# Turning a pair's row maxima one fill earlier, with logits and values one position sooner

### Which function is being tuned?

```python
x = x + 0.5 * ffn(layernorm(x))
x = x + attn(layernorm(x))
x = x + 0.5 * ffn(layernorm(x))
# attn, 16 heads of 8 numbers:
logits = einsum('bhid,bhjd->bhij', q, k) * dh ** (-0.5) + plucker_bias * plucker_scale
logits = where(causal, -inf, logits)
attn = softmax(logits, axis=-1)
out = einsum('bhij,bhjd->bhid', attn, v)
return out @ Wout + bout
```

### What was edited?

The turned maxima of a pair lie in the second fill of the next pair instead of the third. VectorE copies them out ahead of that fill's reductions, not behind them. The DMA that sends them on waits for the second fill to be freed, not the third. All positions of transposed logits and of values in the loop are one fill earlier.

```diff
         TILES = (0, 1, 3, 2)
-        LOGITS = {divmod(FILLS * (p + 2) + 3 + 2 * g, FILLS): (p, g) for p in range(NP) for g in range(3)}
-        VALUES = {divmod(FILLS * (2 * g + 4) + 4 + 2 * i, FILLS): (g, jt)
+        LOGITS = {divmod(FILLS * (p + 2) + 2 + 2 * g, FILLS): (p, g) for p in range(NP) for g in range(3)}
+        VALUES = {divmod(FILLS * (2 * g + 4) + 3 + 2 * i, FILLS): (g, jt)
                   for g in range(NG - 1) for i, jt in enumerate(TILES)}
...
-                sp.wait_ge(m_free, FILLS * (a + 1) + (3 if a < NP - 1 else 1))
+                sp.wait_ge(m_free, FILLS * (a + 1) + (2 if a < NP - 1 else 1))
...
                         m = filled()
+                        if part == 0 and hh == 1 and a:
+                            maxima_out(a - 1, m)
                         for t in ts:
                             last = row_max(a, hh, t, m, junk[(fills - 1) % 3])
-                        if part == 1 and hh == 0 and a:
-                            last = maxima_out(a - 1, m)
                         last.then_inc(m_free, 1)
...
-                if part == 1 and hh == 0 and a:
+                if part == 0 and hh == 1 and a:
                     last = maxima(a - 1, m)
                 last.then_inc(m_full, 1)
```

### Where does the old version spend its time?

How to read it: one execution, slowest core, us unless ns; L and a number is a source line. 1 busy time by engine, 2 the same in 40 slices (tenths; PEclk the granted TensorE clock), 3 DMA queues, 4 the chain that set the end, 5 groups by cost and what they waited for, 6 DMA issues and landing times.

```text
span 222.0 us, 3394 instructions; the slowest of 8 cores (217.5 to 222.0 us)
## 1 busy us (share of the span) xinstructions
PE 211.0 (95%) x1108; PEld 152.5 (69%) x1108; DVE 152.9 (69%) x417; ACT 145.9 (66%) x269; POOL 99.9 (45%) x127
## 2 busy tenths in 40 slices
PE   7898997999999999889999999999999999999994
PEld 2476785888888867457655445768687788888873
DVE  2937848577577888995899953635966767666681
ACT  2569875767767563785786788337966766866651
POOL 3151856976755826070043444100246765665420
PEclk9999999999999999996999999999999999999999
DMA  4992079847400000000000000540029720000001
GB/s 117 273 294 72 6 140 297 285 140 196 142 0 0 0 0 3 3 0 1 4 1 1 6 1 3 150 134 3 0 28 313 249 77 3 0 0 0 0 3 49
DMA packets 16354, 16.63 MB, mean 75 GB/s; under 512 B 1872, under 2 KB 10704, under 8 KB 16336
## 3 DMA queue, kind: packets, MB, share of 16 engines
q1 hardware_dynamic: 15776, 16.27, 25.0%
q10 hardware_dynamic: 560, 0.14, 0.3%
HBM read 16.07 MB, written 0.29 MB: 74 GB/s over the span
## 4 chain that ended last, share of the span: by engine, by line
PE 61%; DVE 16%; DMA 9%; ACT 8%; issue 3%; POOL 3%; DVEq 0%; ACTq 0%; POOLq 0%
PE psum L1144 13%; PE psum L1146 13%; PE psum L1145 13%; DMA shared<-cw_dram 6%; PE psum L1336 5%; PE psum L1306 4%; PE psum L1377 3%; PE psum L1359 3%; DVE psum L862 3%; ACT shared L615 2%; DVE qt L866 2%; DVE shared L898 2%; DMA x_sb<-in_L_attn_x 2%; PE psum L1259 1%; DMA cw_dram<-cw_rows 1%
## 5 line engine op out<-in xcount | busy, mean ns | idle before, releaser
L862 DVE TENSOR_TENSOR psum<-psum,shared 128x512 f32<-128x512 f32 x62 | 43.1, 698 | 31.8 <-ACT shared L615 31.5
L615 ACT ACTIVATE shared<-psum 128x512 f32<-128x512 f32 x62 | 37.0, 601 | 35.7 <-PE psum L1146 35.7
L1144 PE MATMUL psum<-xt_hi,w_hi 128*128 128x512 f32 x128 | 51.3, 401 | 1.8 <-ACT shared L615 1.2
L1146 PE MATMUL psum<-xt_hi,w_lo 128*128 128x512 f32 x128 | 50.7, 396 | 0.0
L1145 PE MATMUL psum<-xt_lo,w_hi 128*128 128x512 f32 x128 | 50.7, 396 | 0.0
L468 POOL TENSOR_TENSOR w_lo<-w_raw,w_hi 128x512 fp32r<-128x512 f32 x22 | 28.5, 1294 | 32.7 <-ACT w_hi L655 32.4
L866 DVE TENSOR_TENSOR qt<-psum,qt 128x512 fp32r<-128x512 f32 x62 | 42.2, 681 | 0.5 <-ACT qt L622 0.3
L622 ACT CAST qt<-psum 128x512 fp32r<-128x512 f32 x62 | 36.1, 585 | 2.7 <-DVE psum L862 2.6
L1144 PEld LDWEIGHTS psum<-xt_hi,w_hi 128*128 128x128 f32 x128 | 24.1, 188 | 9.4 <-ACT shared L615 2.0
L474 POOL TENSOR_TENSOR shared<-shared 128x512 f32<-128x512 f32 x14 | 18.1, 1293 | 26.0 <-DVE shared L898 25.9
L1146 PEld LDWEIGHTS psum<-xt_hi,w_lo 128*128 128x128 f32 x128 | 24.1, 188 | 5.7
(11 more groups left out here) (185 smaller groups left out, 288.6 us busy)
## 6 DMA issues: line engine op xcount, KB each, us to landing
shared<-cw_dram SPq DMA_DIRECT2D x16, 256.0 KB, 6.8
w_raw<-in_L_ffn_w_gate SPq DMA_DIRECT2D x8, 256.0 KB, 4.4
w_raw<-in_L_ffn_w_up SPq DMA_DIRECT2D x8, 256.0 KB, 5.3
w_raw<-in_L_ffn_w_down SPq DMA_DIRECT2D x8, 256.0 KB, 6.5
kcat<-in_L_ffn_w_gate SPq DMA_DIRECT2D x6, 256.0 KB, 5.7
kcat<-in_L_ffn_w_up SPq DMA_DIRECT2D x6, 256.0 KB, 6.5
kcat<-in_L_ffn_w_down SPq DMA_DIRECT2D x6, 256.0 KB, 7.8
qt<-mt SPq DMA_DIRECT2D x16, 2.0 KB
```

Source lines behind the costliest of these rows:

```text
L615: nc.scalar.activation(s_buf[:, f % 2, :], gate(n, f), ACT.Silu).then_inc(silu_done, 1)
L862: nc.vector.tensor_tensor(up(n, f), up(n, f), s_buf[:, f % 2, :], ALU.mult).then_inc(h_done, 1)
L1144: nc.tensor.matmul(o, a_hi, b_hi, start=start, stop=False)
L1146: return nc.tensor.matmul(o, a_lo, b_hi, start=False, stop=stop)
```

### How long did it take before?

| what | us |
|---|---|
| median of 3 runs | 223.42 |
| the profiled execution's own time | 223.8 |
| its span, slowest core | 222.0 |
| spans of the 8 cores | 217.5 to 222.0 |
| TensorE busy | 211.0 (95%) |
| VectorE busy | 152.9 (69%) |
| ScalarE busy | 145.9 (66%) |
| GpSimd busy | 99.9 (45%) |

### Did it help?

Run time stayed within half a per cent, up by 0.46%.

The kernel after the change takes 223.49 us (median of 20 runs, 222.87 to 224.95), beside 222.96 us (20 runs) for the kernel before in the same comparison. The ratio is 1.0046 with a 95% interval of 1.0024 to 1.0067: slower by about half a per cent, 1.0 us. The two medians alone lie 0.53 us apart.

A forecast was written before the change was run, and what follows sets the result against it. The prediction took TensorE and VectorE to bound the kernel by turns where the change acts. Gains of 0.4 us and 0.18 us, about 0.6 us off 223.42 us, gave 222.8 us, with 221.6 to 224.3 us holding it 8 times in 10.

The forecast's parts named there:

- a stall is paid back, since VectorE has its next fill ready: New pair's start: TensorE's longer wait for the previous pair's last reduction, already 0.27 us, costs nothing, VectorE's first fill being ready.
- Logits and values away from the wide fills, 0.4 us: Before the fourth and fifth fills: half of VectorE's 0.38 us idle, 0.19 us, saved in two of eight pairs.
- The end of the loop, 0.18 us from TensorE's wait for the outputs' copy: Loop's end: ScalarE's 0.58 us copy of the outputs starts one fill sooner, so TensorE's 0.18 us wait for it goes.
- The sum, 0.6 us gained: Attention stage: both gains together take about 0.6 us off 223.42 us, carried to the end of the kernel.
- The way named for the other side, a stall of 0.69 us at the start of three pairs: Unrepaid wait for the 0.69 us reduction: net 1.5 us more, 224.9 us; slower by over 0.5% had chance 0.15.
- The second stretch that the prediction took as one between two copies of maxima: Stretch after the 4.17 us one: VectorE busy for all its time, read as showing that two engines bound by turns.

### Why was the prediction wrong?

The main cause of the loss is TensorE's clock in the second pair. Turning the first pair's maxima between the second and third fill of the second pair makes the stretch at 1.2 GHz around them last 6.8 us, not 3.4 us, on the cores whose clock falls there. Moving that one turn in the kernel before, and nothing else, gave a ratio of 1.0089 to the kernel before; putting that one turn back in the changed kernel gave 0.9934, with the rest of the change in place. The changed kernel itself stood at 1.0046. The measured 223.49 us lies close to the 222.8 us that the prediction gave, and inside its range, though the time moved the other way than forecast (222.96 us before in the same comparison). That closeness is luck: a gain of 0.8 us and a loss by the clock, which had no term, nearly cancel.

**The step that failed: a stall is paid back, since VectorE has its next fill ready.** The prediction priced the earlier turn only by its wait for the pair's last reduction, and expected it to be paid back. In the fifth to eighth pair it is: their last reductions lie 3.80 to 3.82 us apart after the change and 3.82 to 3.85 us before. But in the second pair the cost is no such wait: the last reduction is over at 97.83 us on core 0 after the change, and the turn starts at 98.62 us, behind the fill. In that pair, which has no transposed logits and no values, the turn stands alone between two fills of row logits, with a change from 64 rows of the array to 128 and back around it. From the first pair's last reduction to the second's it is 5.05 us, not 4.53 us, at full clock. Putting the fourth pair's turns beside the maxima brought it to 4.70 us.

**The step that was missing: the clock.** The prediction had no term for it, though the profile before showed granted clocks of 0.992 on five of eight cores and a stretch of 3.4 us at half clock at the start of the attention. With the change a core whose clock falls there loses 3.0 us by it (45.8 less 42.8 us from VectorE's first operation on `v_sb` to the output projection), and 1.5 us before (45.1 less 43.6 us). About three of four cores run below full clock with the change, and the slowest of eight sets the time, so the cores at full clock seldom count. With matmuls on unused data put into both kernels ahead of the stretch the clock held there on every profiled core, and the change then gained 1.0 us (220.92 against 221.97 us).

**Logits and values away from the wide fills, 0.4 us: wrong as a cause.** The idea was that logits and values stand in front of the wide fills and keep VectorE waiting there. Moved alone, with all maxima left in the third fill, they cost 0.3 us at full clock, and the fifth to eighth pair took 4.07 to 4.16 us each, not 3.82 to 3.85 us. VectorE's idle before the fifth fill hardly shrank in the changed kernel, from 0.38 to 0.34 and 0.31 us. What the changed kernel gains in the third and fourth pair is 0.37 and 0.31 us. In the third pair on core 0 most of the gain stood elsewhere: before, VectorE was idle 0.20 us ahead of the second fill and 0.51 us ahead of the third; after, it was idle once, 0.40 us ahead of the copy of the maxima. With logits and values alone moved the third pair gained nothing and the fourth 0.12 us. Whether the maxima moved alone in these pairs would bring it was not tried.

**The end of the loop, 0.18 us from TensorE's wait for the outputs' copy: mis-sized.** The outputs' copy does start one fill sooner. But the wait of 0.18 us, which was to go, stays; instead copy, wait and the values behind it all come 0.54 us sooner against the last reduction (0.05 us after its start, not 0.59 us). From that reduction to the output projection it is 11.54 us after the change and 12.09 us before.

**The sum, 0.6 us gained, was near what a core at full clock does**: 0.52 us lost in the second pair, 0.37 and 0.31 us gained in the third and fourth, 0.09 us in the four after, 0.55 us from the last reduction to the output projection, together 0.8 us gained. That it came near is luck too, as neither term was right. And it was a forecast for cores that keep their clock, where most do not.

**The way named for the other side, a stall of 0.69 us at the start of three pairs, is not what happened.** With the turn during the second pair alone put back, the turns in the later pairs still wait for their last reductions, and that kernel is 0.7% faster than before.

**A row that was read as something else.** The second stretch that the prediction took as one between two copies of maxima (core 7, 120.25 to 124.30 us) runs 0.55 us past the next copy, which comes at 123.75 us. Between the copies it is 3.50 us, with VectorE busy throughout, as read; no term changes by it.

Why some cores keep their clock in the same kernel, 22% of them after the change and 33% before, was not tried. Nor is it shown how the turn of eight columns and the changes around it keep the clock down, only that they do, and not without exception: with the fourth pair's turns beside it (4.70 us for the second pair) three profiled cores had the short stretch and one the long one.

### What carries over to other kernels?

Where a profile shows TensorE's clock falling on most cores, that stretch is part of the cost of every edit near it: here 0.5 us more time in the second pair came with 1.5 us lost through the clock, which outweighed the 0.8 us gained at full clock over the whole attention. Compare cores of the same clock first, to see what an edit does by itself, and then see how many cores are left at each clock. Small work that needs another shape of the array belongs beside work of that shape, and matmuls on unused data in the waits ahead of a fall can pay where the fall costs more than they do: they took the kernel before to a ratio of 0.9948, and the changed kernel from 1.0046 to 0.9895.

### What did the runs show of the hardware?

- The stretch at 1.2 GHz came after TensorE had waited 1.01 us for VectorE, far less than the stretch itself; on core 5 of both kernels TensorE had been busy again for 2.4 us when the clock fell. The Trainium skill says in "TensorE: Matmul & The Clock Gate", section "A second HAM failure mode: psum-queue depth-cycling", that frequent short idle gaps between groups of matmuls can make the clock go down and up. The traces here agree: with six matmuls on unused data ahead of the stretch the mean clock stayed at 0.997 or more on 40 of 40 cores of the changed kernel and on 79 of 80 of the kernel before.
- The stretches around the second pair came in two lengths, 3.4 and 6.8 us, with nothing in between in any profile. With the one turn moved there, the second pair took 5.05 us and not 4.53 us at full clock, and the stretch was 6.8 us on seven of seven cores that had one, where in the kernel before it was 3.4 us on five of five.
- At 1.2 GHz the changes between 64 and 128 rows take longer too: in the changed kernel's second pair the weight loads for the turned queries behind the maxima and for the next fill sit idle 0.33 us each on core 5, where it is 0.19 and 0.17 us on core 0 at 2.4 GHz.
- The place of the fall doesn't set the length by itself. On core 4 of the kernel before the clock fell 2.9 us after the first `v_sb` operation and stayed down 3.4 us; on core 6 of the kernel after it fell 3.0 us after it and stayed down 6.8 us.
